# Two-layer graph attention on one core: weight vectors loaded as rows, half the zero matmuls, two weight products moved two steps on, and more places to land the adjacency matrix

## The chip, the cores and the metric

The kernel runs on one core of one Trainium2 chip. A core has five engines that run their own instruction streams and meet only at semaphores: TensorE (PE, with its weight loads PEld), VectorE (DVE), ScalarE (ACT), GpSimd (POOL) and SyncE (SP, which here only issues DMAs). The metric is the device time of one execution in microseconds (us).

## The reference

The input is x (4096 x 128, float32) and a symmetric 0/1 adjacency matrix adj (4096 x 4096, int32, 64 MiB). Two layers follow each other:

```
h      = x @ W_fc + b_fc
score  = (h @ w_att[:d])[:, None] + (h @ w_att[d:])[None, :] + b_att
alpha  = softmax(where(adj > 0, score, -1e9), axis=1)
x      = layernorm(x + alpha @ h)

h      = x @ W
e      = (h @ a[:D])[:, None] + (h @ a[D:])[None, :]
e      = where(e > 0, e, 0.01 * e)
att    = softmax(where(adj > 0, e, -1e12), axis=1)
x      = layernorm(x + elu(att @ h))
```

## The kernel before

The 4096 nodes are 32 tiles of 128, in 8 groups of 4 tiles. Each group of adjacency rows is worked in 4 column quarters, which makes 32 steps k = 0..31 (`STEPS`); one step reads four pieces of the matrix, each 128 rows x 1024 columns of int32 (512 KB), so there are 128 pieces in all. What lies in SBUF is one byte per entry of the whole matrix (`store`, 32 rows of 4096 bytes per partition) so that the second layer needs no second load.

**Preparation (8 rounds p).** TensorE turns four tiles of x (`turn_x`, L876), ScalarE copies them out (L381), TensorE multiplies by the weights (`make_h`, L884), ScalarE takes the exponential of the source scores (L389), VectorE weighs the rows with it (`weigh`, L624 to L630), and ScalarE and GpSimd split the result into two parts for the main loop. The weight matrix that `make_h` uses has three score columns, which come from three small products of the turned weights with the attention vectors (L1006 to L1008). Ahead of them stand twelve matmuls of zeros (`WARM`, L998). The attention vectors a and the bias b are loaded as columns, one element per partition.

**Main loop (steps k).** For step k VectorE makes masks of four pieces (`convert`, L576), TensorE turns them (`turn_masks`, L897), ScalarE stores them as bytes (`store_masks`, L399), ScalarE and VectorE widen them again for the matmuls (`widen`, L408 and L639), and TensorE sums over neighbours (`aggregate`, L910, 16 matmuls of 512 columns). Each engine's order is written out by hand. TensorE's iteration k is: turn the masks of step k, aggregate step k-1, and at the start of each new group finish the group before (`rows_back`, L925). VectorE's iteration k is: convert the first two pieces of step k, widen a part of step k-1, convert the other two, widen another part. VectorE so converts the masks of the step that TensorE turns next while TensorE aggregates.

**The second layer's weights.** `second_weights` (VectorE, L597 to L599) prepares them in round p = 1 of the preparation; two matmuls (L1021 and L1022, semaphore `w_made`) follow the preparation on TensorE; `take_weights` (VectorE, L606 to L616) waits for `w_made` at the end of iteration k = 1.

**Where the pieces land.** SP issues all loads on one queue, in order (L270). A piece lands in one of 4 places of `adj_sb`, or in one of 8 whole rows of `store` that belong to the last two groups of tiles, as long as the masks of that group aren't due. `pieces()` chooses the place used longest ago, and SP waits until that many pieces are converted. With 12 places a piece waits for the conversion of the one 12 before it; in the group before last 8 places are open, in the last group 4.

**Second layer.** From some 200 us on TensorE sums with float32 matmuls of 512 columns (L952, L972), in two shares, and the results are projected, normalised and stored.

Of the kernel before, what the change touches and what calls it, by code (L numbers as in the profile page):

```python
# [52 lines left out]
WARM = 12  # L53


SLOTS = 12


def pieces():

    out, at = [], [-1] * SLOTS
    for k in range(STEPS):
        g = k // QUARTERS
        for t in range(GROUP):
            s = min((s for s in range(SLOTS) if s < 4 or GROUPS - 2 + (s - 4) // GROUP > g),
                    key=lambda s: (at[s], s))  # L70
            out.append((k, t, s, at[s] + 1))
            at[s] = len(out) - 1
    return out


def fast_path(nc, ident, flag, x_rows, adj_rows, out_rows, w_fc, b_fc, w_att, b_att, w_gat, a_gat):
    with ExitStack() as ctx:
# [36 lines left out]
        b_col, row_mean, b_att_sb = (sb(n, [P, 1], F32) for n in ("b_col", "row_mean", "b_att_sb"))  # L114
        a_cols = sb("a_cols", [P, 4], F32)
# [37 lines left out]
        w_ps, wa_ps = banks[:, 0, 0:2 * D], banks[:, 1, 0:6]  # L153
# [5 lines left out]
        def landing(i):  # L159
            s = plan[i][2]  # L160
            return adj_sb[:, s, :] if s < 4 else store[:, TILES - 8 + s - 4, :].bitcast(I32)
# [5 lines left out]
        def rows_of(first):  # L167
# [13 lines left out]
            "prep_step", "w0_ready", "w1sd_ready", "w_made", "back_ready", "dconst_ready", "w_turned", "wT_ready", "wa_done"))  # L181
        x_turned, xT_ready, h_ready, e_ready, e_held, g_ready, hi_ready, feat_ready = (sem(n) for n in (
# [75 lines left out]
        def _(sp):  # L258
            sp.dma_start(w0, w_fc).then_inc(w_landed, 16)
            for g in range(4):  # L260
                sp.dma_start(x_sb[:, 8 * g:8 * g + 8, :].rearrange("p (q b) f -> p q (b f)", b=2),
                             x_rows[:, 4 * g:4 * g + 4, :]).then_inc(x_landed[g], 16)
                if g < 2:
                    sp.dma_start(a_cols[:, g:g + 1], w_att.rearrange("(s d o) -> s d o", s=2, o=1)[g]
                                 ).then_inc(a_landed, 16)
            for i, (k, t, s, freed) in enumerate(plan):
                if freed:
                    sp.wait_ge(converted, freed)
                g, c = k // QUARTERS, k % QUARTERS
                sp.dma_start(landing(i), adj_rows[2 * g + t // 2, t % 2, :, c * QW:(c + 1) * QW]  # L270
                             ).then_inc(adj_landed[s], 16)
# [291 lines left out]
        def _(dve):  # L563
# [7 lines left out]
            def convert(i):  # L571
                s = plan[i][2]
                dve.wait_ge(adj_landed[s], 16 * (1 + sum(p[2] == s for p in plan[:i])))
                if i >= 6:
                    dve.wait_ge(mask_turned, i - 5)
                nc.vector.tensor_scalar(mask8[:, i % 6, :], landing(i), 0.0, float(MASK_BYTE), ALU.is_gt, ALU.mult  # L576
                                        ).then_inc(converted, 1)

            def first_weights():
# [11 lines left out]
                nc.vector.tensor_copy(dconst[:, 1:2], wa_ps[:, 5:6])  # L591
                nc.vector.tensor_tensor(dconst[:, 0:1], wa_ps[:, 4:5], b_att_sb[:, :], ALU.add).then_inc(dconst_ready, 1)

            def second_weights():
                dve.wait_ge(ident_ready, 1)
                dve.wait_ge(dconst_ready, 1)
                nc.vector.tensor_copy(last_rep, ident[:, P - 1:P].to_broadcast([P, P]))  # L597
                link(nc.vector.tensor_scalar(w1sd[:, 2:4], w1sd[:, 0:2], b_col[:, :], None, ALU.mult))
# [173 lines left out]
            for p in range(PREPS):  # L772
                weigh(p)
                if p == 1:
                    second_weights()
                if 2 <= p < 2 + GROUP:
                    convert(p - 2)
            for k in range(1, STEPS + 1):
# [22 lines left out]
                if k == 1:  # L801
                    take_weights()
# [66 lines left out]
        def _(pe):  # L869
# [138 lines left out]
            nc.tensor.matmul(wa_ps[:, 4:6], b_col[:, :].to_broadcast([P, P]), a_cols[:, 0:2], start=True, stop=True  # L1008
# [10 lines left out]
            pe.wait_ge(g_ready, PREPS)  # L1019
            pe.wait_ge(w1sd_ready, 1)  # L1020
            nc.tensor.matmul(h_ps[:, 0, 0, 0:D + 2], last_rep, w1[:, 0:D + 2], start=True, stop=True)  # L1021
            nc.tensor.matmul(h_ps[:, 0, 1, 0:4], ones, w1[:, D:D + 4], start=True, stop=True).then_inc(w_made, 1)  # L1022
            for k in range(1, STEPS):
# [17 lines left out]
                if s == 0 and g >= 1:  # L1041
                    rows_back(g - 1)
            for n in range(4):
# [265 lines left out]
```

## Time and profile before

| | |
|---|---|
| time, median of 3 runs | 461.26 us (459.27 to 461.33) |
| profiled execution: time, span | 460.12 us, 458.4 us |
| busy: PE, DVE, ACT, POOL | 415.1 (91%), 342.7 (75%), 335.2 (73%), 109.9 (24%) us |
| chain that ended last, by engine | PE 64%, DVE 13%, ACT 9%, POOL 5%, DMA 4%, issue 3% |
| pieces landing in store, adj_sb: count, median from issue to landing | 72, 7.6 us; 56, 7.4 us |
| SP's queue waiting for conversions (L270) | 131.2 us in 115 waits, longest 8.6 us |

A time in a row is microseconds from the start of the span; the second number is the duration. In brackets at the end of a row stands how long the engine was idle before it and what ended that. PEclk is the clock granted to TensorE as a share of 2.4 GHz, so 0.50 is 1.2 GHz.

### The profile page before, as it was taken

What the parts mean: (1) busy time and instruction counts of PE and PEld (TensorE: products, weight loads), DVE (VectorE), ACT (ScalarE), POOL (GpSimd) and SP (SyncE); (2) the same over time, 40 slices, a digit from 0 to 9 for tenths busy, and PEclk for the clock granted to TensorE, in tenths of its full rate; (3) what the DMA queues carried; (4) which work ended last, traced back from release to release, by engine and by line L of the source; (5) the groups of instructions that cost most, each with busy time, mean ns of one, the idle gap of its engine ahead of it and who ended that gap; (6) DMA issues with size and microseconds to landing.
All of it is one profiled execution on the core that took longest, in us unless ns stands there. A gap on an engine that the chain in (4) does not pass through costs nothing.

```text
span 458.4 us, 5801 instructions
## 1 busy us (share of the span) xinstructions
PE 415.1 (91%) x1818; PEld 254.5 (56%) x1818; DVE 342.7 (75%) x621; ACT 335.2 (73%) x407; POOL 109.9 (24%) x147
## 2 busy tenths in 40 slices
PE   6869999999999998989999999999999999989920
PEld 3747787878778786754444444444444444434420
DVE  1797698979898896787687667667676788887563
ACT  2566788788888988588697877877878766675362
POOL 1440011202020210050330000000003876668122
PEclk9878999999999999999999999999999999999975
DMA  7999999999997979500000000000000000000002
GB/s 219 410 397 361 387 395 386 411 409 409 408 410 277 387 266 357 184 0 0 0 0 2 0 0 0 0 0 0 0 0 0 10 15 23 23 23 24 0 1 71
DMA packets 23901, 71.78 MB, mean 157 GB/s; under 512 B 3137, under 2 KB 7490, under 8 KB 23874
## 3 DMA queue, kind: packets, MB, share of 16 engines
q1 hardware_dynamic: 23152, 71.38, 40.9%
q8 instruction: 14, 0.23, 0.2%
q10 hardware_dynamic: 722, 0.07, 0.1%
q14 instruction: 13, 0.11, 0.1%
HBM read 69.34 MB, written 2.10 MB: 156 GB/s over the span
## 4 chain that ended last, share of the span: by engine, by line
PE 64%; DVE 13%; ACT 9%; POOL 5%; DMA 4%; issue 3%; ACTq 1%; DVEq 0%
PE banks L952 26%; PE banks L910 23%; PE banks L972 7%; PE banks L897 4%; DVE ring L714 4%; POOL y L332 3%; DVE mask L576 3%; DMA adj_sb<-in_adj 3%; ACT ring L445 2%; ACT ring L408 2%; ACT y L473 2%; ACT ring L476 2%; DMA b_att_sb<-in_L_gnn_b_att 1%; DVE stats L752 1%; PE banks L925 1%
## 5 line engine op out<-in xcount | busy, mean ns | idle before, releaser
L714 DVE SCALAR_TENSOR_TENSOR ring<-ring,store 128x1536 f32<-128x1536 f32 x96 | 150.7, 1578 | 50.1 <-ACT ring L445 49.3
L952 PE MATMUL banks<-ring,feats 128*128 128x512 f32 x320 | 138.1, 592 | 1.2 <-DVE ring L714 1.2
L910 PE MATMUL banks<-ring,feat 128*128 128x512 f32 x512 | 127.8, 402 | 6.2 <-ACT ring L408 6.2
L910 PEld LDWEIGHTS banks<-ring,feat 128*128 128x128 f32 x512 | 95.3, 191 | 26.6 <-issue 4.7
L445 ACT ACTIVATE ring<-grow_a,minus,fac 128x1536 f32<-128x1536 f32 x64 | 92.8, 1451 | 21.7 <-PE banks L952 21.5
L952 PEld LDWEIGHTS banks<-ring,feats 128*128 128x128 f32 x320 | 60.6, 190 | 76.7 <-issue 70.9
L972 PE MATMUL banks<-ring,feats 128*128 128x512 f32 x192 | 85.8, 596 | 2.8 <-DVE ring L714 2.3
L399 ACT COPY store<-banks 128x2048 uint16<-128x2048 uint16 x31 | 57.9, 1866 | 19.8 <-PE banks L897 19.8
L445 ACT ACTIVATE ring<-grow_b,minus,fac 128x1536 f32<-128x1536 f32 x32 | 52.9, 1679 | 18.7 <-PE banks L972 18.7
L408 ACT CAST ring<-store 128x1024 fp32r<-128x1024 uint8 x62 | 62.6, 1049 | 4.3 <-PE banks L910 2.1
L972 PEld LDWEIGHTS banks<-ring,feats 128*128 128x128 f32 x192 | 35.3, 190 | 48.8 <-issue 46.2
L639 DVE CAST ring<-store 128x1024 fp32r<-128x1024 uint8 x66 | 46.2, 704 | 18.2 <-ACT store L399 12.0
L339 POOL TENSOR_SCALAR feats<-x_sb,low,nlow 128x127 f32<-128x127 f32 x32 | 29.2, 913 | 125.5 <-PE banks L972 116.3
L576 DVE TENSOR_SCALAR mask<-store 128x1024 uint8<-128x1024 int32 x72 | 47.2, 697 | 0.0
L897 PE MATMUL banks<-ident,mask 128*128 128x128 bf16 x512 | 37.7, 222 | 7.7 <-DVE mask L576 7.6
L304 POOL TENSOR_TENSOR var<-mv,eps 128x4 f32<-128x4 f32 x8 | 5.4, 680 | 162.1 <-DVE mv L671 162.1
L576 DVE TENSOR_SCALAR mask<-adj_sb 128x1024 uint8<-128x1024 int32 x56 | 38.4, 719 | 4.6 <-DMA adj_sb<-in_adj 4.6
L897 PEld LDWEIGHTS banks<-ident,mask 128*128 128x128 bf16 x512 | 29.9, 99 | 17.3 <-issue 8.4
L332 POOL TENSOR_TENSOR y<-y,x_sb 128x512 f32<-128x512 f32 x6 | 13.3, 2225 | 24.8 <-DVE y L741 24.8
L440 ACT ACTIVATE feats<-x_sb,nlow,low 128x127 f32 (+1 forms) x32 | 15.7, 491 | 2.3 <-PE banks L952 0.4
L473 ACT ACTIVATE y<-banks,linv 128x128 f32<-128x128 f32 x32 | 9.3, 392 | 8.9 <-DVE linv L737 8.9
L420 ACT ACTIVATE x_sb<-y,shift,rstd 128x128 f32<-128x128 f32 x32 | 13.2, 484 | 2.9 <-DVE shift L677 2.9
(123 smaller groups left out, 271.0 us busy)
## 6 DMA issues: line engine op xcount, KB each, us to landing
store<-in_adj SPq DMA_DIRECT2D x72, 512.0 KB, 7.6
adj_sb<-in_adj SPq DMA_DIRECT2D x56, 512.0 KB, 7.4
x_sb<-in_x SPq DMA_DIRECT2D x4, 512.0 KB, 7.0
out_x<-y SPq DMA_DIRECT2D x8, 256.0 KB, 2.2
store<-in_L_gnn_W ACTq DMA_DIRECT2D x1, 64.0 KB, 1.9
store<-in_L_gnn_W_fc SPq DMA_DIRECT2D x1, 64.0 KB, 2.3
a_cols<-in_L_gnn_a ACTq DMA_DIRECT2D x2, 0.5 KB, 4.7
a_cols<-in_L_gnn_w_att SPq DMA_DIRECT2D x2, 0.5 KB, 5.1
```

Source lines behind the costliest of these rows:

```text
L332: nc.gpsimd.tensor_tensor(y[:, rows(g), :], y[:, rows(g), :], x_sb[:, rows(g), :], ALU.add).then_inc(y_ready, 1)
L339: nc.gpsimd.tensor_scalar(feats[:, u, 0:D - 1], x_sb[:, j, 0:D - 1], low[:, j:j + 1], nlow[:, j:j + 1], ALU.mult, ALU.add)
L399: nc.scalar.copy(store[:, rows(g), c * QW:(c + 1) * QW].bitcast(U16), turned[:, k % 2].rearrange("p t q l -> p t (q l)").bitcast(U16)).the ...
L408: nc.scalar.copy(ring_slot(n), masks(k, n)).then_inc(grown_act, 1)
L445: nc.scalar.activation(to, source, ACT.Relu, bias=minus1[:, :], scale=fac[:, bass.ds(j, 1)]).then_inc(excess_ready, 1)
L576: nc.vector.tensor_scalar(mask8[:, i % 6, :], landing(i), 0.0, float(MASK_BYTE), ALU.is_gt, ALU.mult).then_inc(converted, 1)
L639: nc.vector.tensor_copy(ring_slot(n), masks(k, n)).then_inc(grown_dve, 1)
L714: nc.vector.scalar_tensor_tensor(out=r, in0=r, scalar=1.0, in1=m, op0=ALU.add, op1=ALU.mult).then_inc(weights_ready, 1)
L897: last = nc.tensor.transpose(turned[:, k % 2, t, m, :], rows_[:, m * P:(m + 1) * P], ident16[:, :])
L910: last = nc.tensor.matmul(acc[:, g % 2, :], feat[:, 2 * q + b, part, :], ring1[:, n, b * GROUP * P:(b + 1) * GROUP * P], start=(q == 0 and ...
L952: ins = nc.tensor.matmul(acc_of(g), feats[:, u, :], ring[u][c][:, at_:at_ + BANK], start=isinstance(j, int) and j == 0, stop=last)
L972: ins = nc.tensor.matmul(acc_of(g), feats[:, 2 + j % DEEP, :], late_ring[j % DEEP][:, at_:at_ + BANK], start=j == 0, stop=last)
```

## The change

Four parts.

- The halves of w_att and of a, and b_fc, are loaded as five rows of 512 bytes, by three DMAs of ScalarE's queue, in the place of five DMAs of 128 single elements (two on SP's queue, three on ScalarE's). TensorE turns the five rows into columns, VectorE copies them (`a_cols`, now with b as its fifth column). b_att, still one element to each partition, gets its own semaphore, which only VectorE waits for. The second layer's matrix W moves from ScalarE's queue to SP's, ahead of x.
- 6 matmuls of zeros in the place of 12.
- `second_weights` moves from round p = 1 to the end of VectorE's iteration k = 1, `take_weights` from the end of iteration k = 1 to that of k = 2, and the two matmuls of `w_made` from ahead of the main loop to the end of TensorE's iteration k = 2.
- 8 more landing places: the column quarters of the mask rows of the last two groups. A quarter is open while its group runs, until its own step. It holds a piece as 4 runs of 1 KB in each partition.

```diff
-WARM = 12
-SLOTS = 12
+WARM = 6
+SLOTS = 20
+def slot_units(s):
+    if s < 4:
+        return {(s, c) for c in range(QUARTERS)}
+    if s < 12:
+        return {(TILES + s - 4, c) for c in range(QUARTERS)}
+    g, c = divmod(s - 12, QUARTERS)
+    return {(TILES + GROUP * g + t, c) for t in range(GROUP)}
+def slot_open(s, k):
+    if s < 4:
+        return True
+    if s < 12:
+        return k // QUARTERS < GROUPS - 2 + (s - 4) // GROUP
+    g, c = divmod(s - 12, QUARTERS)
+    first = QUARTERS * (GROUPS - 2 + g)
+    return first <= k <= first + c and k < STEPS - 1
...
+            g, c = divmod(s - 12, QUARTERS)
+            first = TILES - 8 + GROUP * g
+            return store[:, first:first + GROUP, c * QW:(c + 1) * QW].bitcast(I32)
...
             sp.dma_start(w0, w_fc).then_inc(w_landed, 16)
+            sp.dma_start(w1[:, 0:D], w_gat).then_inc(w_landed, 16)
...
-                if g < 2:
-                    sp.dma_start(a_cols[:, g:g + 1], w_att.rearrange("(s d o) -> s d o", s=2, o=1)[g]
-                                 ).then_inc(a_landed, 16)
...
-            act.dma_start(w1[:, 0:D], w_gat).then_inc(w_landed, 16)
-            for s in range(2):
-                act.dma_start(a_cols[:, 2 + s:3 + s], a_gat.rearrange("(s d) o -> s d o", s=2)[s]).then_inc(a_landed, 16)
-            act.dma_start(b_col[:, :], b_fc.rearrange("(d o) -> d o", o=1)).then_inc(a_landed, 16)
-            act.dma_start(b_att_sb[:, :], b_att.to_broadcast([P, 1])).then_inc(a_landed, 16)
+            act.dma_start(a_rows[0:2, :], w_att.rearrange("(s d) -> s d", s=2)).then_inc(a_landed, 16)
+            act.dma_start(a_rows[2:4, :], a_gat.rearrange("(s d) o -> s (d o)", s=2)).then_inc(a_landed, 16)
+            act.dma_start(a_rows[4:5, :], b_fc.rearrange("(o d) -> o d", o=1)).then_inc(a_landed, 16)
+            act.dma_start(b_att_sb[:, :], b_att.to_broadcast([P, 1])).then_inc(b_att_landed, 16)
...
+                dve.wait_ge(a_turned, 1)
+                nc.vector.tensor_copy(a_cols[:, :], a_ps).then_inc(a_ready, 1)
...
-                dve.wait_ge(a_landed, 16 * 6)
...
+                dve.wait_ge(b_att_landed, 16)
...
-                if p == 1:
-                    second_weights()
...
                 if k == 1:
+                    second_weights()
+                if k == 2:
                     take_weights()
...
+            pe.wait_ge(a_landed, 16 * 3)
+            nc.tensor.transpose(a_ps, a_rows, ident[0:5, 0:5]).then_inc(a_turned, 1)
             turn_x(0)
             pe.wait_ge(wT_ready, 1)
-            pe.wait_ge(a_landed, 16 * 6)
+            pe.wait_ge(a_ready, 1)
...
-            pe.wait_ge(g_ready, PREPS)
-            pe.wait_ge(w1sd_ready, 1)
-            nc.tensor.matmul(h_ps[:, 0, 0, 0:D + 2], last_rep, w1[:, 0:D + 2], start=True, stop=True)
-            nc.tensor.matmul(h_ps[:, 0, 1, 0:4], ones, w1[:, D:D + 4], start=True, stop=True).then_inc(w_made, 1)
...
+                if k == 2:
+                    pe.wait_ge(g_ready, PREPS)
+                    pe.wait_ge(w1sd_ready, 1)
+                    nc.tensor.matmul(h_ps[:, 0, 0, 0:D + 2], last_rep, w1[:, 0:D + 2], start=True, stop=True)
+                    nc.tensor.matmul(h_ps[:, 0, 1, 0:4], ones, w1[:, D:D + 4], start=True, stop=True).then_inc(w_made, 1)
```

How the instructions stand. First TensorE before the change, from the last round of the preparation on: L884 is `make_h`, L1021 and L1022 are the two matmuls of `w_made`, L897 turns masks, L910 aggregates step 0.

```order
L884 MATMUL banks<-store 128x131 x4
L1021 MATMUL banks<-store 128x130
L1022 MATMUL banks<-store 128x4
L897 MATMUL banks<-ident_55,mask_54 128x128 x16
L910 MATMUL banks<-ring_52,feat 128x512 x16
```

TensorE after the change, from the masks of step 2 on: L930 turns masks, L943 aggregates step 1, L1077 and L1078 are the two matmuls.

```order
L930 MATMUL banks<-ident_55,mask_54 128x128 x16
L943 MATMUL banks<-ring_52,feat 128x512 x16
L1077 MATMUL banks<-store 128x130
L1078 MATMUL banks<-store 128x4
L930 MATMUL banks<-ident_55,mask_54 128x128 x16
```

The two matmuls have moved from ahead of the masks of step 1 to behind the aggregation of step 1 and ahead of the masks of step 3.

VectorE before, at the end of iteration 1: L639 widens, L606 to L616 is `take_weights`, whose first instruction waits for `w_made`, L576 converts for step 2.

```order
L639 CAST ring_52<-store 128x1024
L606 TENSOR_TENSOR w_out<-store,banks 128x128
L607 COPY w_out<-ident 128x1
L608 COPY a_sum<-banks 128x2
L609 COPY back<-ident 128x127
L610 TENSOR_SCALAR back<-ident 128x1
L611 COPY back<-ident 128x1
L612 TENSOR_TENSOR back<-w1sd,banks 128x2
L613 COPY w1sd<-banks 128x2
L615 TENSOR_TENSOR back<-back,store 128x128
L616 SCALAR_TENSOR_TENSOR back<-w1sd,ident,back 128x2
L576 TENSOR_SCALAR mask_54<-store 128x1024 x2
```

VectorE after, at the end of iteration 2: L672 widens, L639 to L649 is `take_weights`, L606 converts for step 3.

```order
L672 CAST ring_52<-store 128x1024
L639 TENSOR_TENSOR w_out<-store,banks 128x128
L640 COPY w_out<-ident 128x1
L641 COPY a_sum<-banks 128x2
L642 COPY back<-ident 128x127
L643 TENSOR_SCALAR back<-ident 128x1
L644 COPY back<-ident 128x1
L645 TENSOR_TENSOR back<-w1sd,banks 128x2
L646 COPY w1sd<-banks 128x2
L648 TENSOR_TENSOR back<-back,store 128x128
L649 SCALAR_TENSOR_TENSOR back<-w1sd,ident,back 128x2
L606 TENSOR_SCALAR mask_54<-adj_sb 128x1024 x2
```

The same ten instructions stood ahead of the conversions of step 2 and now stand ahead of those of step 3.

SP's queue, the loads of the last two groups and those before them, first before, then after the change; 128x4x256 is a piece that lands in a quarter.

```order
L270 DMA store<-in_adj 128x1024 x4
L270 DMA adj_sb<-in_adj 128x1024 x4
L270 DMA store<-in_adj 128x1024 x4
L270 DMA adj_sb<-in_adj 128x1024 x16
L276 DMA out_x<-y_100 128x2x256 x8
```

```order
L301 DMA store<-in_adj 128x4x256 x3
L301 DMA store<-in_adj 128x1024 x4
L301 DMA adj_sb<-in_adj 128x1024 x4
L301 DMA store<-in_adj 128x4x256 x5
L301 DMA adj_sb<-in_adj 128x1024 x4
L301 DMA store<-in_adj 128x4x256 x2
L301 DMA adj_sb<-in_adj 128x1024 x6
```

Of the last 28 pieces ten land in quarters. The piece that a load waits for is now 9 to 11 before it in the group before last, 6 to 9 before it in the last group, and 4 before it for the last two pieces.

## Rows read from the trace of the kernel before

**Rows 1.** The chain that ended last: start, duration, work, whole run.

```profile
2.69 6.43 DMA b_att_sb<-in_L_gnn_b_att
...
33.76 5.94 PE banks L910 x16
...
40.61 3.72 PE banks L910 x16
...
137.37 3.91 PE banks L910 x16
...
172.51 5.74 DMA adj_sb<-in_adj
...
186.30 0.44 PE banks L943 x4
...
235.96 107.29 PE banks L952 x250
```

**Rows 2.** The timeline of all engines, 0 to 24 us: start, duration, instructions.

```profile
6.04 0.66 PE L876 MATMUL banks<-ident,x_sb 128*128 128x128 f32 x4 [0.35 <-DMA x_sb<-in_x]
...
12.46 1.95 PE L884 MATMUL banks<-store 128*128 128x131 f32 x8
...
15.55 1.18 DVE L597 COPY store<-ident 128x128 f32<-128x128 f32 x1
...
15.91 0.27 ACT L389 ACTIVATE store<-banks,dconst 128x4 f32<-128x4 f32 x1 [0.21 <-PE banks L884]
...
16.14 1.06 PE L884 MATMUL banks<-store 128*128 128x131 f32 x8
...
17.97 0.16 DVE L624 TENSOR_SCALAR store<-store 128x4 f32<-128x4 f32 x1
```

**Rows 3.** Busy time by stretch: PE, PEld, DVE, ACT, POOL, PEclk, DMA share, GB/s.

```profile
13.00:14.00 1.00, 1.00 (x7) 1.00 (x7) 0.04 (x1) 0.28 (x1) 0.00 (x0) 0.50 1.03 410
...
26.00:28.00 2.00, 0.91 (x8) 0.71 (x7) 1.06 (x4) 1.05 (x3) 1.39 (x2) 1.00 1.02 406
...
30.00:32.00 2.00, 0.87 (x7) 0.35 (x5) 2.00 (x3) 1.89 (x2) 1.27 (x1) 0.50 1.04 385
```

**Rows 4.** The timeline around the weight products and steps 2 and 3.

```profile
28.19 0.80 PE L1021 MATMUL banks<-store 128*128 128x130 f32 x2 [1.28 <-DVE store L630]
...
28.79 0.43 PE L1022 MATMUL banks<-store 128*128 128x4 f32 x2
...
33.62 0.27 DVE L606 TENSOR_TENSOR w_out<-store,banks 128x128 f32<-128x128 f32 x1
...
34.91 1.28 DVE L576 TENSOR_SCALAR mask<-store 128x1024 uint8<-128x1024 int32 x2
...
40.42 1.29 DVE L576 TENSOR_SCALAR mask<-adj_sb 128x1024 uint8<-128x1024 int32 x2
...
43.23 1.29 DVE L576 TENSOR_SCALAR mask<-adj_sb 128x1024 uint8<-128x1024 int32 x2
...
44.44 0.69 DVE L639 CAST ring<-store 128x1024 fp32r<-128x1024 uint8 x1
...
45.05 3.91 PE L910 MATMUL banks<-ring,feat 128*128 128x512 f32 x16
```

**Rows 5.** The page's DMA issues: tile, queue, count, KB each, median us to landing.

```profile
store<-in_adj SPq DMA_DIRECT2D x72, 512.0 KB, 7.6
```

**Rows 6.** The timeline of the last two groups: aggregations of steps 24, 25, 28, 29.

```profile
157.86 3.91 PE L910 MATMUL banks<-ring,feat 128*128 128x512 f32 x16 [0.80 <-ACT ring L408]
...
163.37 3.92 PE L910 MATMUL banks<-ring,feat 128*128 128x512 f32 x16
...
179.23 2.99 PE L910 MATMUL banks<-ring,feat 128*128 128x512 f32 x12
...
186.49 3.92 PE L910 MATMUL banks<-ring,feat 128*128 128x512 f32 x16
```

**Rows 7.** Busy time by stretch in the last group.

```profile
168.00:170.00 2.00, 2.00 (x13) 1.65 (x11) 1.97 (x11) 1.77 (x1) 0.43 (x1) 1.00 0.03 12
```

More of the change, by code:

```diff
@@ L52 @@
 PLAIN = 5
-WARM = 12
-SLOTS = 12
+WARM = 6
[15 more added lines that the diff above has]
+    return first <= k <= first + c and k < STEPS - 1
 def pieces():
-    out, at = [], [-1] * SLOTS
+    out, last = [], {}
     for k in range(STEPS):
-        g = k // QUARTERS
         for t in range(GROUP):
[L69 to L72, printed above, removed]
+            held = {s: max(last.get(u, -1) for u in slot_units(s)) for s in range(SLOTS) if slot_open(s, k)}
+            s = min(held, key=lambda s: (held[s], s))
+            for u in slot_units(s):
+                last[u] = len(out)
+            out.append((k, t, s, held[s] + 1))
     return out
@@ L113, in fast_path @@
         minus1, one = sb("minus1", [P, 1], F32), sb("one", [P, 1], F32)
-        b_col, row_mean, b_att_sb = (sb(n, [P, 1], F32) for n in ("b_col", "row_mean", "b_att_sb"))
-        a_cols = sb("a_cols", [P, 4], F32)
+        row_mean, b_att_sb = sb("row_mean", [P, 1], F32), sb("b_att_sb", [P, 1], F32)
+        a_cols = sb("a_cols", [P, 5], F32)
+        b_col = a_cols[:, 4:5]
         dconst, w1sd, a_sum = sb("dconst", [P, 4], F32), sb("w1sd", [P, 4], F32), sb("a_sum", [P, 2], F32)
@@ L152, in fast_path @@
         wT = prep(23, 0, [2 * D])
-        w_ps, wa_ps = banks[:, 0, 0:2 * D], banks[:, 1, 0:6]
+        a_rows = prep(19, 0, [D])[0:5, :]
+        w_ps, a_ps, wa_ps = banks[:, 0, 0:2 * D], banks[:, 1, 0:5], banks[:, 0, 2 * D:2 * D + 6]
         plan = pieces()
@@ L160, in landing, with shaped @@
             s = plan[i][2]
-            return adj_sb[:, s, :] if s < 4 else store[:, TILES - 8 + s - 4, :].bitcast(I32)
+            if s < 4:
+                return adj_sb[:, s, :]
+            if s < 12:
+                return store[:, TILES - 8 + s - 4, :].bitcast(I32)
+            g, c = divmod(s - 12, QUARTERS)
+            first = TILES - 8 + GROUP * g
+            return store[:, first:first + GROUP, c * QW:(c + 1) * QW].bitcast(I32)
+        def shaped(i, ap):
+            return ap if plan[i][2] < 12 else ap.rearrange("p (a j) -> p a j", a=GROUP)
         turned = banks[:, 0:4, :].rearrange("p b c -> p (b c)").bitcast(BF16).rearrange(
@@ L269, in _ @@
                 g, c = k // QUARTERS, k % QUARTERS
-                sp.dma_start(landing(i), adj_rows[2 * g + t // 2, t % 2, :, c * QW:(c + 1) * QW]
+                sp.dma_start(landing(i), shaped(i, adj_rows[2 * g + t // 2, t % 2, :, c * QW:(c + 1) * QW])
                              ).then_inc(adj_landed[s], 16)
@@ L575, in convert @@
                     dve.wait_ge(mask_turned, i - 5)
-                nc.vector.tensor_scalar(mask8[:, i % 6, :], landing(i), 0.0, float(MASK_BYTE), ALU.is_gt, ALU.mult
+                nc.vector.tensor_scalar(shaped(i, mask8[:, i % 6, :]), landing(i), 0.0, float(MASK_BYTE), ALU.is_gt, ALU.mult
                                         ).then_inc(converted, 1)
@@ L596, in second_weights @@
                 dve.wait_ge(dconst_ready, 1)
+                dve.wait_ge(a_ready, 1)
                 nc.vector.tensor_copy(last_rep, ident[:, P - 1:P].to_broadcast([P, P]))
-                link(nc.vector.tensor_scalar(w1sd[:, 2:4], w1sd[:, 0:2], b_col[:, :], None, ALU.mult))
+                link(nc.vector.tensor_scalar(w1sd[:, 2:4], w1sd[:, 0:2], b_col, None, ALU.mult))
                 nc.vector.tensor_copy(w1[:, D:D + 4], w1sd[:, :]).then_inc(w1sd_ready, 1)
@@ L1002, in _ @@
             nc.tensor.transpose(w_ps[:, D:2 * D], w1[:, 0:D], ident[:, :]).then_inc(w_turned, 1)
+            pe.wait_ge(a_landed, 16 * 3)
+            nc.tensor.transpose(a_ps, a_rows, ident[0:5, 0:5]).then_inc(a_turned, 1)
             turn_x(0)
             pe.wait_ge(wT_ready, 1)
-            pe.wait_ge(a_landed, 16 * 6)
+            pe.wait_ge(a_ready, 1)
             nc.tensor.matmul(wa_ps[:, 0:2], wT[:, 0:D], a_cols[:, 0:2], start=True, stop=True)
             nc.tensor.matmul(wa_ps[:, 2:4], wT[:, D:2 * D], a_cols[:, 2:4], start=True, stop=True)
-            nc.tensor.matmul(wa_ps[:, 4:6], b_col[:, :].to_broadcast([P, P]), a_cols[:, 0:2], start=True, stop=True
+            nc.tensor.matmul(wa_ps[:, 4:6], b_col.to_broadcast([P, P]), a_cols[:, 0:2], start=True, stop=True
                              ).then_inc(wa_done, 1)
```

1 line of the change is left out of this document (added).

## The prediction

> **What bounds the kernel now.** I read the chain of waits first, to see which engine carries which stretch; then the timeline of the preparation, of steps 1 to 3 and of the last two groups, where the change has its parts; the stretches with TensorE's granted clock; and the page's DMA issues.
>
> The chain shows three regimes [rows 1]. Up to 33.76 us it runs through a DMA (b_att, issued at 2.69, 6.43 long) and through small pieces of several engines. From there it is TensorE nearly without a break, one aggregation after the other, and the second layer from 235.96 is TensorE alone, 250 matmuls in 107.29 us. So an earlier or later start of TensorE's main loop passes to the end unchanged, and a stall in the loop isn't made up. Two stretches of DMA stand in the last group, the first 5.74 and the other about as long; they look like 12 us to be had and aren't, as the fourth part shows.
>
> Two facts matter beside it. The clock: TensorE has 1.2 GHz (PEclk 0.50) at 13 to 14 us and again at 30 to 32 [rows 3], and the aggregation that starts at 33.76 takes 5.94 in place of the 3.72 of the one that follows [rows 1]. The slow one comes after 26 to 28 us, where TensorE was busy for 0.91 of 2.00 us [rows 3]. And the cover of the loads: with 12 places a piece is issued 12 conversions ahead, 12 x 1.28 = 15.4 us (a group of 16 pieces takes 157.86 - 137.37 = 20.49 us, 1.28 each [rows 1, 6]), and lands after 7.6 [rows 5]. Some 7.8 us of lead remain, so the loop could start several us earlier without starving.
>
> **Part 1, the front.** The three small products that `make_h` needs wait for all six small loads, the last of which is b_att, at 2.69 + 6.43 = 9.12 us [rows 1]. TensorE had finished turning the first tiles of x at 6.04 + 0.66 = 6.70 [rows 2] and stood. With three short row loads, and b_att no longer asked for by TensorE, the release is the turned x: 9.12 - 6.70 = 2.42 us earlier. The added turn of five rows and copy of five columns lie before 6.04, where TensorE waits for x; without that cover they cost what small instructions do here, 0.43 and 0.16 [rows 2, 4]. W on SP's queue puts x's first load one issue later, the two column loads that go away save two such issues for the rest of x; I leave x at 6.04, and as bounds let it come 1.0 earlier or later. b_att may still be late; what waits for it now is VectorE's last sum and behind that the first exponential, which comes later than the products.
>
> Then `second_weights`: VectorE starts it at 15.55 and is at the third weighing at 17.97, although that weighing's exponential was done at 15.91 + 0.27 = 16.18 [rows 2]. Moved away, it gives up to 1.79. The next weighing waits for its own exponential, so I take 1.6. Its new place, the end of iteration 1, is where `take_weights` stood, 34.91 - 33.62 = 1.29 long [rows 4], beside an aggregation at half clock; it costs nothing there, and if it did, less than what left.
>
> Front: 2.42 + 1.6 = 4.0. Upper end 5.0 (x 1.0 earlier). Lower end 2.2: if TensorE goes through two more rounds at half clock, each `make_h` costs 1.95 in place of 1.06 [rows 2], 2 x 0.89 = 1.8 less.
>
> **Part 2, the new wait.** `take_weights` waits for `w_made`. Before, those matmuls were long done, and VectorE converted step 3 from 40.42 on, while TensorE aggregated step 1 [rows 4]. Now they stand behind that aggregation in TensorE's order, and behind the waiting instruction in VectorE's stand the conversions of step 3, for which TensorE's next masks wait. So the two engines run one after the other once. In before's clock: the aggregation ends at 40.61 + 3.72 = 44.33 [rows 1]. The two matmuls took 28.79 + 0.43 - 28.19 = 1.03 at 1.2 GHz [rows 4], 0.5 at full clock: 44.83. `take_weights` 1.29: 46.12. Then two conversions with a widening and two more: the second half takes 45.05 - 43.23 = 1.82 from its first conversion to the start of the aggregation, and the first half with its widening about the same (1.29, and 45.05 - 44.44 = 0.61 for the widening, 1.90 with nothing overlapped) [rows 4]. The aggregation of step 2 starts at 46.12 + 1.86 + 1.82 = 49.80, not at 45.05: 4.7 us lost (4.3 to 5.2). ScalarE's storing goes on beside it, and the following steps keep their cadence, since VectorE converts one aggregation ahead again.
>
> **Part 3, the clock in that gap.** From 44.3 to 49.8 TensorE has the two matmuls and 16 turns to do, some 1.5 us of 5.5. That is a smaller share than the 0.91 of 2.00 ahead of the slow aggregation at 33.76 [rows 3], so I expect 1.2 GHz again and one aggregation at 5.94 in place of 3.72 [rows 1]: 2.2 us. Bounds: 0 if the clock holds, 4.4 if it takes two aggregations to come back. The slow first aggregation stays as it is, since the thin stretch ahead of it stays.
>
> **Part 4, the last two groups.** In the rhythm of the groups before, the aggregation of step 28 is due at 157.86 + 20.49 = 178.35 and comes at 179.23, 0.88 late; from 24 to 25 it is 5.51, from 28 to 29 it is 7.26, of which 0.44 are the spread of sources that the last group adds: 1.31 late [rows 1, 6]. Sum 2.2 us; that is all that the landing places can give back, since behind it TensorE doesn't wait for pieces. The queue stood dry at 168 to 170 us, at 12 GB/s [rows 7], for want of places. Now the loads wait for the piece 9 to 11, then 6 to 9 back: 6 x 1.28 = 7.7 us against 7.6 to landing [rows 5]. That just suffices for most, and the last two pieces, still 4 back, come when TensorE doesn't wait for them. I take the whole 2.2; bounds 0 and 2.2. A conversion that reads 4 runs should cost as any other: the widening reads a strided view of as many bytes in 0.69 [rows 4]. A piece in 1 KB runs may land slower.
> By the Trainium skill (DMA: Bandwidth & Descriptors, Why small descriptors are slow (HBM only)) each packet has a fixed overhead of about 3 cycles beside its 32-byte beats; as an estimate from that page 1 KB runs take 7% longer than 4 KB ones, ten pieces some 0.9 us in all, and no run here shows it yet.
>
> **The sum.** The profiled execution took 460.12. 460.12 - 4.0 + 4.7 + 2.2 - 2.2 = 460.8. The median of the runs is 461.26, 1.14 above the profiled one, so 462.0 in the measure that counts. A difference within 0.5%, 2.3 us, can't be told from no change: faster means below 459.0, slower above 463.6.
>
> **The rivals.**
> - The clock holds in the gap and x comes earlier: 460.12 - 5.0 + 4.7 - 2.2 = 457.6, 458.8 on the median. For it: TensorE isn't quite idle in the gap. Against it: the slow aggregation at 33.76. Chance 0.25.
> - The gap costs the clock for longer. From the aggregation of step 2 on, one at half clock is followed by a second: 4.4 in place of 2.2, 463.0, 464.2 on the median. It decides if step 3 too starts before the clock is back. For it: the clock in rows 3 is low before 30 us and the aggregation of 33.76 is slow to its end. Against: the next one there was at full clock. Chance 0.17.
> - The landing quarters don't do what they say. 6 places back is no more than the time to landing, and ten pieces in short runs are slower; then the 2.2 stay lost: 463.0, 464.2 on the median. For it: 7.7 against 7.6. Against: with fewer loads in flight one lands sooner (5.74 in the chain). Chance 0.08.
> - TensorE stays cold at the front. With half the zero matmuls it goes through two more rounds at 1.2 GHz, front 2.2 in place of 4.0: 462.6, 463.8 on the median. Against: it has 1.2 GHz at 13 to 14 us [rows 3] in spite of twelve. Chance 0.08.
> The Trainium skill (TensorE: Matmul & The Clock Gate, What's actually happening) says that the throttled clock is the default and that activity releases it; by that rule the half of the zero matmuls that goes would be missed, and the last rival would hold. The rows show the release gone by 13 us with all twelve of them.
>
> **How the numbers follow.** The forecast holds with 0.42, at 459.0 to 463.6, "same". Faster is the first rival, 0.25. Slower are the other three, 0.33. The range is from somewhat under the first rival, 457.7, to the rivals above with a little of two of them together, 465.6.
>
> **What would show it.** Right: on TensorE a gap of 4 to 5 us behind the two matmuls of `w_made`, ended by VectorE's conversions, with VectorE's `take_weights` waiting for TensorE just before; a granted clock of 0.5 in and behind it; the first `make_h` 2.4 earlier than before; the DMA busy through the last group, and the aggregations of steps 28 and 29 in their rhythm. Wrong: VectorE reaching `take_weights` when `w_made` is already done, a front that moves by less than 2 or more than 5, or aggregations of the last group still waiting for pieces.

## The result

The changed kernel takes 463.81 us in the median of 5 runs (463.5 to 464.23), the kernel before 461.26 (459.27 to 461.98) beside it: a ratio of 1.0064, 95% interval 1.0039 to 1.0089, so it is slower by some 0.6%. The predicted 462.0 is 1.8 low; the time lies inside the range, and 0.2 us beyond the 463.6 from which the text counts it as slower. The profiled execution took 463.50 us, its span is 461.7.

The chain that ended last in the changed kernel; columns as in [rows 1]. L943 is `aggregate`, L985 the second layer, L909 `turn_x`.

```profile
1.65 6.28 DMA x_sb<-in_x
...
34.58 4.56 PE banks L943 x16
...
40.05 3.73 PE banks L943 x16
...
49.22 5.72 PE banks L943 x16
...
55.85 3.72 PE banks L943 x16
...
163.78 3.91 PE banks L943 x16
...
184.30 3.91 PE banks L943 x16
...
190.43 3.65 PE banks L943 x16
...
239.61 107.29 PE banks L985 x250
```

Three rows of the chain of the kernel before that [rows 1] don't have: the aggregations of steps 2, 3 and 29.

```profile
45.24 3.72 PE banks L910 x16
...
49.88 3.74 PE banks L910 x16
...
186.74 3.68 PE banks L910 x16
```

The second layer starts at 239.61 and not at 235.96, 3.65 later, and the difference of the starts gives each stretch its share. Steps 0 to 3 are the first four aggregations of each chain; step 24 of the kernel before stands in [rows 6]. Each column is one execution.

| stretch | before | after | difference | predicted |
|---|---|---|---|---|
| up to the aggregation of step 0 | 33.76 | 34.58 | +0.82 | -4.0 |
| from step 0 to step 1 | 6.85 | 5.47 | -1.38 | 0 |
| from step 1 to step 2: the wait | 4.63 | 9.17 | +4.54 | +4.7 |
| from step 2 to step 3: the clock | 4.64 | 6.63 | +1.99 | +2.2 |
| from step 3 to step 24 | 107.98 | 107.93 | -0.05 | 0 |
| from step 24 to step 29: the loads | 28.88 | 26.65 | -2.23 | -2.2 |
| from step 29 to the second layer | 49.22 | 49.18 | -0.04 | 0 |

Three terms came out as predicted in this pair of executions; the front didn't. Its timeline in the changed kernel (L917 is `make_h`; L657, the first instruction of the weighing, is what L624 is before; L330 is GpSimd's part), to hold against [rows 2]:

```profile
7.98 1.11 PE L909 MATMUL banks<-ident,x_sb 128*128 128x128 f32 x4 [3.42 <-DMA x_sb<-in_x]
...
10.91 1.95 PE L917 MATMUL banks<-store 128*128 128x131 f32 x8
...
13.51 1.95 PE L917 MATMUL banks<-store 128*128 128x131 f32 x8
...
15.97 1.06 PE L917 MATMUL banks<-store 128*128 128x131 f32 x8
...
17.30 1.06 PE L917 MATMUL banks<-store 128*128 128x131 f32 x8
...
17.92 2.95 POOL L330 TENSOR_TENSOR feat<-store,feat 128x512 fp32r<-128x512 f32 x2 [0.22 <-ACT feat L424]
...
19.66 1.23 DVE L657 TENSOR_SCALAR store<-store 128x4 f32<-128x4 f32 x1
```

b_att is gone from TensorE's path, but x's first load lands 1.94 later (7.98, not 6.04), the turn takes 1.11 and not 0.66, and the first two `make_h` take 1.95 each: by these durations TensorE is at 1.2 GHz until about 15.5 us. Two rows of before, of the same engine, that [rows 2] don't have (L1006 is the first of the three small products):

```profile
9.26 0.35 PE L1006 MATMUL banks<-a_cols,store 128*128 128x2 f32 x2 [2.56 <-DMA b_att_sb<-in_L_gnn_b_att]
...
10.39 1.42 PE L884 MATMUL banks<-store 128*128 128x131 f32 x8
```

There the turn ran at full speed (0.66), TensorE stood 2.56 us for b_att, and only then the rounds became slow: 1.42, then 1.95 at 12.46.

The gap of step 3 in the timeline (L1078 is the second matmul of `w_made`, L639 the start of `take_weights`, L606 converts, L930 turns masks), then in the waits of 36 to 60 us (us in total, times, longest), then by stretch:

```profile
43.84 0.28 PE L1078 MATMUL banks<-store 128*128 128x4 f32 x2
44.16 0.29 DVE L639 TENSOR_TENSOR w_out<-store,banks 128x128 f32<-128x128 f32 x1 [4.21 <-PE banks L1078]
...
45.46 1.29 DVE L606 TENSOR_SCALAR mask<-adj_sb 128x1024 uint8<-128x1024 int32 x2
...
46.29 1.12 PE L930 MATMUL banks<-ident,mask 128*128 128x128 bf16 x8 [2.17 <-DVE mask L606]
...
48.98 5.96 PE L943 MATMUL banks<-ring,feat 128*128 128x512 f32 x16
```

```profile
DVE w_out L639 <- PE banks L1078: 4.2, 1, 4.2
```

```profile
46.00:48.00 2.00, 1.00 (x8) 0.59 (x8) 2.00 (x5) 0.00 (x0) 0.00 (x0) 0.63 0.36 66
50.00:52.00 2.00, 2.00 (x6) 1.62 (x5) 0.36 (x1) 1.97 (x2) 0.00 (x0) 0.50 1.03 416
168.00:170.00 2.00, 2.00 (x25) 1.90 (x24) 1.93 (x8) 0.86 (x2) 0.00 (x0) 1.00 0.47 98
```

VectorE stands 4.2 us for `w_made`, TensorE 2.17 for VectorE, and in that thin stretch the granted clock falls (0.63, then 0.50): the aggregation behind it is slow. The last row answers to [rows 7]: at 168 to 170 us the queue now moves 98 GB/s where it moved 12, and the chain holds no DMA stretch in the last group any more.

### The profile page after: what moved, and what is told of

Read it like the earlier page. It is cut to its first block, busy times and chain, and to the rows that moved or that the text cites. A ratio compares the mean times of both kernels' runs of the same rounds, so it can differ in the third digit from the quotient of the medians.

```text
span 461.7 us, 5789 instructions
## 1 busy us (share of the span) xinstructions
PE 416.4 (90%) x1813; PEld 256.8 (56%) x1813; DVE 341.9 (74%) x622; ACT 335.1 (73%) x407; POOL 110.2 (24%) x147
## 4 chain that ended last, share of the span: by engine, by line
PE 70%; DVE 11%; ACT 8%; POOL 5%; issue 2%; DMA 1%; SPq 0%; ACTq 0%; DVEq 0%
PE banks L943 27%; PE banks L985 26%; PE banks L1005 7%; PE banks L930 5%; DVE ring L747 4%; POOL y L363 3%; ACT ring L475 2%; ACT ring L438 2%; DVE mask L606 2%; ACT y L503 2%; ACT ring L506 2%; PE banks L958 2%; DMA x_sb<-in_x 1%; DVE stats L785 1%; PE banks L917 1%
## 5 line engine op out<-in xcount | busy, mean ns | idle before, releaser
L985 PE MATMUL banks<-ring,feats 128*128 128x512 f32 x320 | 138.1, 592 | 1.2 <-DVE ring L747 1.2
L943 PE MATMUL banks<-ring,feat 128*128 128x512 f32 x512 | 128.4, 403 | 7.0 <-ACT ring L438 7.0
L943 PEld LDWEIGHTS banks<-ring,feat 128*128 128x128 f32 x512 | 95.9, 193 | 27.7 <-issue 5.7
L985 PEld LDWEIGHTS banks<-ring,feats 128*128 128x128 f32 x320 | 60.6, 190 | 76.7 <-issue 70.9
L672 DVE CAST ring<-store 128x1024 fp32r<-128x1024 uint8 x66 | 46.2, 704 | 21.2 <-ACT store L429 14.1
L606 DVE TENSOR_SCALAR mask<-store 128x1024 uint8<-128x1024 int32 x78 | 51.1, 696 | 0.0
L930 PE MATMUL banks<-ident,mask 128*128 128x128 bf16 x512 | 38.2, 225 | 10.0 <-DVE mask L606 9.9
L930 PEld LDWEIGHTS banks<-ident,mask 128*128 128x128 bf16 x512 | 30.2, 100 | 19.5 <-issue 9.6
L606 DVE TENSOR_SCALAR mask<-adj_sb 128x1024 uint8<-128x1024 int32 x50 | 34.4, 725 | 0.0
```

The source lines that it names most:

```text
L606: nc.vector.tensor_scalar(shaped(i, mask8[:, i % 6, :]), landing(i), 0.0, float(MASK_BYTE), ALU.is_gt, ALU.mult).then_inc(converted, 1)
L672: nc.vector.tensor_copy(ring_slot(n), masks(k, n)).then_inc(grown_dve, 1)
L930: last = nc.tensor.transpose(turned[:, k % 2, t, m, :], rows_[:, m * P:(m + 1) * P], ident16[:, :])
L943: last = nc.tensor.matmul(acc[:, g % 2, :], feat[:, 2 * q + b, part, :], ring1[:, n, b * GROUP * P:(b + 1) * GROUP * P], start=(q == 0 and ...
L985: ins = nc.tensor.matmul(acc_of(g), feats[:, u, :], ring[u][c][:, at_:at_ + BANK], start=isinstance(j, int) and j == 0, stop=last)
```

## The experiments

Eleven kernels. Each time is a median, with the ratio to the kernel before on the same chip and its 95% interval. The kernel before had medians of 460.87 to 461.41 there, so a difference of medians from two experiments can be off by half a us.

### The four terms apart

**take_later**: `take_weights` one iteration later.

```diff
-                if k == 2:
+                if k == 3:
                     take_weights()
```

> The changed kernel with take_weights at the end of VectorE's iteration 3 in place of 2, nothing else. Theory (the wait behind the weight products): VectorE no longer waits for TensorE there, the gap of 5.4 us behind the aggregation of step 1 goes, and so does the fall of the clock, since TensorE is busy throughout. Cadence of the aggregations of steps 1 and 2 back from 9.17 to about 4.63 us (4.5 less) and the aggregation of step 2 back from 5.72 to 3.72 (2.0 less): 463.8 - 6.5 = 457.3. Rival (the wait is made up later, and what the changed kernel lost it lost at the front and in the loads): 463 to 464, no change.

457.72 us, 0.9919 (0.9898 to 0.994). Its chain, from the aggregation of step 0:

```profile
33.58 5.72 PE banks L943 x16
...
40.21 3.73 PE banks L943 x16
...
45.19 3.72 PE banks L943 x16
```

Steps 1 to 2 are 4.98 apart (9.17 in the changed kernel, 4.63 in the kernel before) and the aggregation of step 2 takes 3.72. The wait and the slow clock are both gone, 463.81 - 457.72 = 6.1 us, while x is turned as late as in the changed kernel, at 7.91.

**keep_busy**: the wait stays, TensorE is given work in the gap.

```diff
+            def busy(count):
+                for _ in range(count):
+                    nc.tensor.matmul(banks[:, 5, :], ident[:, :], x_sb[:, 0:4, :].rearrange("p a b -> p (a b)"), start=True, stop=True)
...
+                if k == 3:
+                    busy(1)
                 if k < STEPS - 1:
...
                     nc.tensor.matmul(h_ps[:, 0, 1, 0:4], ones, w1[:, D:D + 4], start=True, stop=True).then_inc(w_made, 1)
+                    busy(2)
```

> The changed kernel with three float32 matmuls of 512 columns that nobody reads, two behind those of `w_made` and one between the two halves of the masks of step 3, in time in which TensorE stands in the gap. The wait of VectorE stays. If the clock is a loss apart from the wait, the aggregation of step 2 takes 3.7 in place of 5.7 and the time falls by 2.0, to 461.8. If the clock falls all the same, or the added matmuls hold the masks up by as much as they save, it stays at 463.8 or is longer by up to 1.

461.42 us, 1.0013 (0.9997 to 1.003). Its waits of 36 to 60 us, its stretch, and its chain at step 2:

```profile
DVE w_out L639 <- PE banks L1084: 4.2, 1, 4.2
```

```profile
46.00:48.00 2.00, 1.52 (x11) 0.72 (x10) 2.00 (x5) 0.00 (x0) 0.00 (x0) 1.00 0.27 31
```

```profile
49.57 3.71 PE banks L943 x16
```

VectorE waits its 4.2 us as before, but the granted clock stays at 1.00 and the aggregation takes 3.71. The clock is a loss of its own, 2.4 us by the medians.

**quarters_only** is the kernel before with the landing quarters alone (the functions `slot_units` and `slot_open`, SLOTS = 20 and the view of a quarter, as in the diff above); **moved_only** is the kernel before with the second layer's weights moved alone.

> The kernel before with the landing quarters alone. Theory: the aggregations of steps 28 and 29 come back to their rhythm, 2.2 us less, 459.0 against 461.3, no stretch without DMA longer than one us in the last group but the one ahead of piece 112. Rival (pieces in runs of 1 KB and only 6 places back are no better): 461 to 462, aggregations of steps 28 and 29 still 0.9 and 1.3 late.

> The kernel before with the moved weights alone (second_weights at the end of iteration 1, take_weights at the end of iteration 2, the two products behind the aggregation of step 1). Theory: the preparation gains 1.0 to 1.6 us, since VectorE's third weighing no longer waits for second_weights; the wait costs 4.5 and the clock behind it 2.0: 461.3 - 1.3 + 6.5 = 466.5. Rival (the wait is hidden or made up): 459.5 to 461.

459.63 us, 0.9964 (0.9937 to 0.999), and 466.75 us, 1.01 (1.0071 to 1.013). In the chain of quarters_only the aggregations of steps 24, 28 and 29 are back in the rhythm of the groups before, 20.52 and 6.14 apart; in the kernel before it is 21.37 and 7.51, with steps 24 and 28 from [rows 6] and step 29 from its chain:

```profile
160.25 3.91 PE banks L940 x16
...
180.77 3.92 PE banks L940 x16
...
186.91 3.65 PE banks L940 x16
```

So the quarters give what was said, 2.2 us by the chain and 1.8 by the medians. The waits of moved_only show the wait by itself:

```profile
DVE w_out L606 <- PE banks L1043: 4.2, 1, 4.2
```

The aggregation behind that wait took 4.95 here and 5.72 in the changed kernel. The gain of 1.0 to 1.6 that I expected in the preparation didn't come: from the fourth `make_h` to the aggregation of step 0 it takes 17.27, against 17.62 in the kernel before and 17.55 in quarters_only.

### The front

Three theories for the 4.8 us missing there: W ahead of x holds x back; one queue is slow in the first microseconds whatever stands first; TensorE is cold for want of zero matmuls. The first two were tried first.

**w_on_act** puts W's load at the head of ScalarE's queue again; **x0_first** leaves it on SP's, behind the first load of x.

```diff
-            sp.dma_start(w1[:, 0:D], w_gat).then_inc(w_landed, 16)
...
+            act.dma_start(w1[:, 0:D], w_gat).then_inc(w_landed, 16)
             act.dma_start(a_rows[0:2, :], w_att.rearrange("(s d) -> s d", s=2)).then_inc(a_landed, 16)
```

```diff
-            sp.dma_start(w1[:, 0:D], w_gat).then_inc(w_landed, 16)
...
                              x_rows[:, 4 * g:4 * g + 4, :]).then_inc(x_landed[g], 16)
+                if g == 0:
+                    sp.dma_start(w1[:, 0:D], w_gat).then_inc(w_landed, 16)
```

> The changed kernel with the load of the second layer's W first on ScalarE's queue again, as before the change; rows, zero matmuls, moved weights and landing quarters stay. Theory (W ahead of x on one queue holds x back: 105 GB/s at 2.0 to 2.5 us with one queue, 226 before with two): x's first load is issued at about 1.2 and lands at 5 to 6 us in place of 7.9, make_h starts 1.5 to 2.5 us earlier than 10.91, time 461.3 to 462.5. Rival 1 (four loads of x issued back to back share the DMA engines, whatever stands ahead): x's first load lands at 7 to 7.6, time 463.3 to 463.8. Rival 2 (the six zero matmuls less, a cold TensorE, are what holds the preparation): x lands earlier, but the third weighing doesn't, and the time stays at 463.8.

> The changed kernel with W on SP's queue still, but behind the first of the four loads of x. If it is W's 64 KB ahead of x on the same queue that holds x back, x's first load lands at about 5.5 in place of 7.9, W itself by 6.5, the first `make_h` starts near 9.5 in place of 10.9 and the time is 461 to 462.5. If one queue is slow in the first microseconds whatever stands first in it, the first turn of x stays at 7.5 or later and the time at 463.8.

460.98 us, 0.9977 (0.9957 to 0.9997), and 461.42 us, 1.0016 (0.9996 to 1.0036). First w_on_act's timeline of TensorE, then that of x0_first:

```profile
5.48 1.11 PE L909 MATMUL banks<-ident,x_sb 128*128 128x128 f32 x4
...
8.41 1.95 PE L917 MATMUL banks<-store 128*128 128x131 f32 x8
...
10.65 1.06 PE L917 MATMUL banks<-store 128*128 128x131 f32 x8
```

```profile
5.77 0.30 PE L1035 MATMUL banks<-ident,store 128*128 128x128 f32 x1 [1.84 <-DMA store<-in_L_gnn_W]
...
6.26 0.66 PE L910 MATMUL banks<-ident,x_sb 128*128 128x128 f32 x4
...
8.15 1.95 PE L918 MATMUL banks<-store 128*128 128x131 f32 x8
```

In w_on_act TensorE no longer waits for x, and turns it at 5.48 in place of 7.98. In x0_first x is there by 6.26 on the same single queue, and the last to come is W. So 64 KB ahead of x hold it back, not the queue as such. Why they cost that much stays open: at the 99 GB/s that the DMA moved from 2 to 3 us in the changed kernel, 64 KB would take 0.7 us (an estimate). Both kernels still have a `make_h` of 1.95.

**warm12** is the changed kernel with twelve zero matmuls (`WARM = 12`) and nothing else; **front_mended** has them and W on ScalarE's queue.

> The changed kernel with twelve matmuls of zeros in the place of six, nothing else. If want of zeros keeps TensorE at 1.2 GHz in the front wherever x lands, the first two `make_h` take about 1.1 in place of 1.95 and the time falls by 2 to 2.5 us, to 461.5. If the zeros only help when x lands as early as they end (5.5 us), the 2 us and more in which TensorE then stands until x lands at 7.9 undo them, one `make_h` or both stay at 1.95 and the time is 463 or above.

> The changed kernel with W's load on ScalarE's queue and twelve matmuls of zeros; the new wait of VectorE stays. If these two are the whole reason why the front didn't come earlier, the aggregation of step 0 starts at about 30.2, 3.6 before that of the kernel before, which is nearly the 4.0 predicted, and the time is 463.81 - 2.83 - 2.35 = 458.6. If something else of the change holds the front back as well, the aggregation of step 0 stays at 32 or later and the time at 460.5 or above.

460.17 us, 1.0001 (0.9981 to 1.0022), and 459.22 us, 0.9957 (0.9942 to 0.9972). Warm12's timeline:

```profile
7.31 0.66 PE L909 MATMUL banks<-ident,x_sb 128*128 128x128 f32 x4 [1.23 <-DMA x_sb<-in_x]
...
8.86 1.08 PE L917 MATMUL banks<-store 128*128 128x131 f32 x8
...
10.22 1.06 PE L917 MATMUL banks<-store 128*128 128x131 f32 x8
```

x is late here too, at 7.31, and yet turn and `make_h` run at full speed: the constant alone is worth 463.81 - 460.17 = 3.6 us (2.9 by the two ratios), more than either theory in the expectation allowed. By the starts of four points in each profile:

| kernel | first turn of x | first `make_h` | fourth `make_h` | aggregation of step 0 |
|---|---|---|---|---|
| before | 6.04 | 10.39 | 16.14 | 33.76 |
| quarters_only, same front as before | 6.70 | 12.05 | 18.53 | 36.08 |
| changed | 7.98 | 10.91 | 17.30 | 34.58 |
| take_later, same front as changed | 7.91 | 10.84 | 16.31 | 33.58 |
| keep_busy, same front as changed | 8.50 | 11.43 | 16.79 | 34.06 |
| w_on_act | 5.48 | 8.41 | 13.31 | 30.59 |
| **both**, same front as w_on_act | 5.43 | 8.37 | 14.57 | 31.85 |
| warm12 | 7.31 | 8.86 | 12.89 | 30.17 |
| front_mended | 6.85 | 8.65 | 12.67 | 29.95 |

One execution doesn't tell how long a front takes. Up to the last two groups quarters_only runs what the kernel before runs, and its aggregation of step 0 starts 2.32 later. First the zero matmuls of the kernel before, then those of quarters_only with its first `make_h`, then its chain:

```profile
1.19 4.29 PE L998 MATMUL banks<-mask 128*128 128x512 bf16 x12 [1.19 <-DVE mask L769]
```

```profile
1.18 5.30 PE L1028 MATMUL banks<-mask 128*128 128x512 bf16 x12 [1.18 <-DVE mask L799]
...
12.05 1.95 PE L914 MATMUL banks<-store 128*128 128x131 f32 x8
```

```profile
36.08 6.09 PE banks L940 x16
```

There the twelve zeros took 5.30 in place of 4.29, b_att landed at 9.96 in place of 9.12, and the first two `make_h` took 1.95 each in place of 1.42 and 1.95. The three executions of the changed kernel's front differ by 1.0. What holds in every profile is this: with the wait for b_att (before, quarters_only, moved_only) the first `make_h` takes 1.42, 1.95 and 1.95 in spite of twelve zeros; without it, six zeros give 1.95 in all six kernels, and twelve give 1.08 or 1.09 in all four.

From the fourth `make_h` on the front takes 17.26 to 17.28 in every kernel with the change but first_busy (17.07). Warm12 against the changed kernel: 0.67 from x, 2.93 - 1.55 = 1.38 from the first turn to the first `make_h`, 6.39 - 4.03 = 2.36 in the next three rounds (1.44 and 1.33 against take_later and keep_busy), sum 4.41. W_on_act: 2.50 from x, nothing between turn and `make_h`, 1.49 in the rounds; sum 3.99. The 1.49 is not W's: w_on_act has one cold `make_h`, while **both**, with the same front, has two again. Between take_later and **both**, which differ by W's place alone, it is 1.73 in the start of the aggregation and 2.06 in the median. The two causes overlap: with twelve zeros W's place is worth 0.22 in the start of the aggregation and 0.95 in the median. Front_mended starts its loop 3.81 earlier than this execution of the kernel before, close to the 4.0 predicted, but the wait of `take_weights` still takes its part.

### Together

**both** is take_later and w_on_act in one, **both_warm12** has twelve zeros as well, and **first_busy** is both_warm12 with three of keep_busy's matmuls ahead of the first aggregation.

```diff
+                if k == 1:
+                    busy(2)
                 for i in half(k, 0):
                     turn_masks(i)
+                if k == 1:
+                    busy(1)
```

> The changed kernel with `take_weights` at the end of iteration 3 and W's load back on ScalarE's queue. If the two losses are separate, their gains add: 463.81 - 6.09 (the first alone) - 2.83 (the second alone) = 454.9 us, the aggregation of step 0 at about 30, the second layer at about 230. The rival: the loop that starts 4 us earlier runs into the loads of the matrix, and part of the front's gain is lost in it; then the time stays at 457 or above and an aggregation between steps 3 and 24 shows a wait for the DMA.

> The kernel before this one (both corrections) with twelve matmuls of zeros in the place of six. If the zeros don't matter for the front, as the 1.2 GHz in it with either number suggests, it takes the same time within 1 us. If TensorE stays cold at the front for want of them (the fourth rival of the prediction), the first `make_h` takes 1.0 to 1.4 in place of 1.95 and the time falls by 1.5 to 3 us.

> The changed kernel with `take_weights` at the end of iteration 3, W on ScalarE's queue and twelve matmuls of zeros, and three float32 matmuls of 512 columns that nobody reads in the thin stretch ahead of the first aggregation (two ahead of the masks of step 1, one between their halves). If the clock falls there for want of work, as in the gap of step 3, the first aggregation takes 3.7 in place of 5.0 and the time falls from 453.3 to about 452.0. If the clock is already low when they start, they run at half speed, hold the masks up and the time is 453.3 or above.

455.66 us, 0.988 (0.9847 to 0.9912); 453.31 us, 0.9832 (0.98 to 0.9863); 452.01 us, 0.9799 (0.9782 to 0.9816). Both: the gains add, within 0.8. Both_warm12: I had expected no difference by then and was wrong, the zeros give 2.35 even where x is early; the fourth rival was right. The stretch ahead of the first aggregation and that aggregation, first in both_warm12, then in first_busy:

```profile
28.00:30.00 2.00, 1.00 (x9) 0.75 (x9) 2.00 (x4) 0.33 (x1) 0.00 (x0) 0.50 1.01 404
```

```profile
30.20 5.04 PE banks L943 x16
```

```profile
28.00:30.00 2.00, 1.10 (x10) 0.90 (x11) 2.00 (x6) 0.29 (x2) 0.00 (x0) 1.00 1.02 408
```

```profile
29.69 3.71 PE banks L943 x16
```

With work ahead of it the clock is at 1.00 there and the first aggregation takes 3.71: 1.3 us, as in the gap of step 3. The intervals of the two ratios overlap, so these rows carry the reading, not the medians. This is the fastest version that was run, 2.0% under the kernel before. In both_warm12 and first_busy b_att is on the chain again: its load takes 7.59 and 7.26 us from 2.33 on, and the third `make_h` waits 0.44 and 0.26 for the weighing behind it.

## Why the prediction came near in its sum and was wrong in one step

**The new wait: right.** 4.54 against 4.7. VectorE waits 4.2 us for `w_made` while TensorE aggregates, TensorE then waits for the conversions behind it; moved_only shows it alone, take_later takes it away.

**The clock in the gap: right in the mechanism.** 1.99 against 2.2; keep_busy keeps the wait, takes the slow clock away and gains 2.4. The first rival, in which the clock holds, fell, and the second too: the aggregation of step 3 is back at 3.72. Its size was partly luck: in the other profiles with the same wait and nothing in the gap the aggregation of step 2 took 5.75 (warm12), 4.95, 4.74, 4.60 and 4.57, so the clock cost from 0.85 to 2.0.

**The last two groups: right.** 2.23 against 2.2, shown by quarters_only. The third rival fell: ten pieces in 1 KB runs kept the rhythm, so what the short runs cost in landing doesn't show in the time. That a conversion from four runs costs as any other held too, 0.69 at most from 160 to 192 us of the changed kernel, though the widening that I compared it with reads a quarter of its bytes (1024 of uint8 against 1024 of int32).

**The front: wrong.** +0.82 in place of -4.0, in this pair of executions. The medians are kinder: of their 2.55 the wait, the clock and the loads make 4.30, which leaves -1.75 for the front and all the rest, where the two profiles have 3.65 - 4.30 = -0.65. Either way the front fell short of the -4.0 by over 2 us, and "a front that moves by less than 2" was one of the prediction's own signs of being wrong. Three statements failed.

- "I leave x at 6.04, and as bounds let it come 1.0 earlier or later." It came 1.94 later. The sum counted W on SP's queue as one issue, 0.46 in the trace; w_on_act shows that the 64 KB cost about 2.5: the first turn starts at 7.3 to 8.5 in the four profiles of kernels with W ahead of x and TensorE waiting for it, and at 5.43 and 5.48 in the two with W on ScalarE's queue and six zeros. Hence even the bound was too near.
- "TensorE stays cold at the front", chance 0.08, was what happened, together with the late x; warm12 puts 1.38 + 2.36 = 3.74 of the start of the loop on it, 2.7 to 2.8 against take_later and keep_busy. My argument against it, that TensorE has 1.2 GHz at 13 to 14 us [rows 3] in spite of twelve zeros, misread the row. Before, TensorE stood 2.56 us for b_att behind the zeros and only then fell back; with that wait gone, twelve zeros carry it through the front at full speed, in all four kernels that have them. The row showed the cost of the wait that the change removes, not the uselessness of the zeros. That the rival's 463.8 is the time measured is a coincidence: it had the front 2.2 earlier. The Trainium skill (TensorE: Matmul & The Clock Gate, What's actually happening) says that activity releases the throttled clock, which spoke for this rival, and warm12 and both_warm12 agree with it, by 3.6 and 2.35 us.
- "so I take 1.6" for `second_weights` moved out: worth about 0.3. From the fourth `make_h` to the loop it is 17.62 and 17.55 with it there (before, quarters_only), 17.27 in moved_only and 17.28 after. Two of its three instructions were long because they ran beside GpSimd, L597 with 1.18 [rows 2]. In the changed kernel the next VectorE instruction stands there in their place, L657 with 1.23 beside GpSimd's 2.95.

Step 0 to step 1 gave 1.38, which I had put at 0: the first aggregation took 4.56 and not 5.94. It was between 4.56 and 6.14 in all profiles but first_busy's, so what it takes in one execution says little of a kernel. Why it varies stays open, and so does why the zeros take 4.29 in one execution and 5.30 in another.

That the forecast came near is luck. The front's miss of 4.8 was partly met by that 1.38 and by how the profiled executions stand to the medians: 1.14 was added from before to reach 462.0, while after's median lies only 0.31 above its profile. The profile that the prediction was worked out from had an early front, as quarters_only shows. The cause of the front's miss is shown by warm12, w_on_act and front_mended: the front part of the change would have brought 3.8 against that profile, 6.1 against quarters_only's, and two of its own edits, half the zeros and W ahead of x, took back 4.6, by the starts of the aggregation (34.58 - 29.95) as by the medians (463.81 - 459.22). The row loads alone were not run.

## What to carry to other kernels

A warm-up that seems useless may be undone by a later wait: when that wait goes, the warm-up starts to pay, so the two edits must be judged together. One profile of a front can lie 2 us from the next one of the same front, so a term there should be read from several. A load moved to another queue can cost what stands behind it there far more than its issue (2.5 us and not 0.46 here). And where an engine waits once on work that another has queued behind a long loop body, look for one iteration later: it cost nothing here and gave back 6.1 us.

## What the hardware showed that I had not expected

- 64 KB ahead of x on one queue made x's first turn 2.5 us later (7.98 against 5.48), though the issue takes 0.46. From 2 to 3 us the DMA moved 99 GB/s in the changed kernel and 181 with W on ScalarE's queue.
- TensorE kept its clock over 1.23 us without work in warm12, and in keep_busy and first_busy a few matmuls that nobody reads held it at 1.00 through stretches in which it otherwise fell to 0.50: worth 2.4 and 1.3 us.
- The same twelve zero matmuls took from 4.29 to 5.30 us in the seven profiles that have them: how soon the clock is released differs from one execution to the next.
- The clock answered late to what TensorE did. In x0_first the turns at 6.26 run at full speed (0.66), behind 1.84 us without work, and the `make_h` at 8.15 runs at half (1.95).
- PEclk reads 1.00 from 2 to 17 us in the changed kernel, while a float32 turn of 128 columns at 3.72 takes 0.42 against 0.27 in warm12, and the first two `make_h` take the 1.95 that the kernel before shows at a PEclk of 0.50 [rows 2, 3]. The column first falls there at 28 to 30 us. Ahead of its first change it couldn't be trusted here; the durations could.
- A small VectorE instruction that meets GpSimd's work stands for it: L597 took 1.18 before, and in its new place (L630, at 34.44 us), with GpSimd idle, 0.21. The Trainium skill (SBUF — State Buffer, SBUF: two separate sides) tells of a port pair that VectorE and GpSimd share and that is held for a whole instruction; L657 with its 1.23 beside GpSimd's 2.95 agrees, for both end at 20.9. The stall passed to what stood next.
